# The last layer's decayed attention as a function of its own, in slots of two units

**Profiler page.** The page is one execution under the profiler, slowest core; times in us unless marked ns, Lnnn a source line. Parts: engine busy times, 40 slices in busy tenths (PEclk is TensorE's granted clock), DMA queues, the critical chain, the costliest instruction groups (busy, mean ns, idle before and its releaser), DMA issues. The chain is left out here.

```text
span 2777.6 us, 58678 instructions
## 1 busy us (share of the span) xinstructions
PE 2225.6 (80%) x16936; PEld 1417.4 (51%) x16940; DVE 2088.1 (75%) x6540; ACT 1560.3 (56%) x6701; POOL 807.5 (29%) x1100
## 2 busy tenths in 40 slices
PE   5999899989998974396508888998868888899845
PEld 2555455557775553296504444555435554466624
DVE  6888799988886767654636667888878888577677
ACT  4777566653333431053207996777447776566557
POOL 2111323300000001775676652111345554000022
PEclk9999899999998975598859998999889999999977
DMA  6300100000000013186411000000000000000000
GB/s 201 140 1 1 35 14 22 23 1 1 0 1 1 0 57 134 52 275 194 152 48 39 1 1 24 17 16 8 1 1 2 2 1 1 31 16 15 1 8 23
DMA packets 58492, 108.45 MB, mean 39 GB/s; under 512 B 11728, under 2 KB 15376, under 8 KB 58000
## 3 DMA queue, kind: packets, MB, share of 16 engines
q1 hardware_dynamic: 40848, 72.28, 7.7%
q0 software_dynamic: 8192, 16.79, 2.1%
q10 hardware_dynamic: 9216, 16.78, 1.6%
HBM read 61.77 MB, written 44.04 MB: 38 GB/s over the span
## 5 line engine op out<-in xcount | busy, mean ns | idle before, releaser
L741 ACT ACTIVATE L3a_probs<-L3a_scored,L3a_nmax 128x128 f32<-128x128 f32 x512 | 198.9, 389 | 78.0 <-POOL L3a_nmax L566 74.0
L1223 ACT ACTIVATE L0x_probs<-bank,L0x_nmax 128x128 f32<-128x128 f32 x512 | 180.1, 377 | 85.3 <-DVE L0x_nmax L1251 84.5
L1223 ACT ACTIVATE L0a_probs<-bank,L0a_nmax 128x128 f32<-128x128 f32 x512 | 180.1, 378 | 62.3 <-DVE L0a_nmax L1257 58.0
L1223 ACT ACTIVATE L2x_probs<-bank,L2x_nmax 128x128 f32<-128x128 f32 x512 | 180.2, 377 | 58.2 <-DVE L2x_nmax L1257 55.8
L2624 ACT ACTIVATE L2a_probs<-bank,L2a_nmax 128x128 f32<-128x128 f32 x512 | 180.0, 424 | 23.9 <-DVE L2a_nmax L2667 18.4
L612 PE MATMUL bank<-L3a_kmask,L3a_qT 128*128 128x512 f32 x256 | 138.1, 622 | 18.7 <-POOL L3a_kmask L584 18.5
L2541 POOL TENSOR_TENSOR L2a_vmask<-L2a_v,L2a_temperature 128x512 f32<-128x512 f32 x128 | 131.0, 1047 | 70.4 <-PE bank L2558 63.6
L2930 ACT ACTIVATE L3x_probs<-bank,L3x_nmax 128x128 f32<-128x128 f32 x256 | 91.8, 390 | 98.7 <-DVE L3x_nmax L2973 98.7
L1840 POOL DMA_INDIRECT slot_x<-L1f_xn_all,L1f_rows x128 | 124.0, 969 | 79.0 <-DVE L1f_rows L2056 40.4
L1545 ACT ACTIVATE L0f_relu<-bank 128x512 f32<-128x512 f32 x128 | 75.7, 597 | 120.5 <-PE bank L1499 120.5
L1850 POOL DMA_INDIRECT L1f_got<-slot_y,L1f_rows x128 | 123.1, 962 | 68.2 <-issue 37.5
(11 more groups left out here) (681 smaller groups left out, 6300.7 us busy)
## 6 DMA issues: line engine op xcount, KB each, us to landing
slot_x<-zeros SPq DMA_DIRECT2D x64, 256.0 KB, 3.5
L1f_x_in<-slot_x SPq DMA_DIRECT2D x64, 256.0 KB, 3.7
slot_y<-L1f_y ACTq DMA_DIRECT2D x64, 256.0 KB, 2.9
L1f_keys_w<-L_ffn_keys SPq DMA_DIRECT2D x8, 512.0 KB, 9.6
L1f_values_w<-L_ffn_values SPq DMA_DIRECT2D x8, 512.0 KB, 10.4
x_res<-x SPq DMA_DIRECT2D x4, 512.0 KB, 5.9
w_L_ffn_W<-L_ffn_W SPq DMA_DIRECT2D x2, 1024.0 KB, 6.0
L0x_ctxT<-ctx_T SPq DMA_DIRECT2D x8, 256.0 KB, 2.7
```

Of the source, the lines that this page charges most:

```text
L741: done = nc.scalar.activation(probs[:, u % 4, batch(c)], src[:, batch(c)], ACT.Exp, bias=nmax[:, b, h:h + 1], accum_out=rsum[:, b, h:h + 1])
L1223: done = nc.scalar.activation(probs[:, u % 4, batch(c)], S_BANK[j][:, batch(c)], ACT.Exp, bias=nmax[:, b, h:h + 1], accum_out=rsum[:, b, h ...
```

**Old kernel.**

| | before |
|---|---|
| profiled execution, its own time | 2779.28 us |
| its span in the profile | 2777.6 us |
| PE (TensorE matmul) busy | 2225.6 us (80%) |
| PEld (weight load) busy | 1417.4 us (51%) |
| DVE (VectorE) busy | 2088.1 us (75%) |
| ACT (ScalarE) busy | 1560.3 us (56%) |
| POOL (GpSimd) busy | 807.5 us (29%) |
| mean granted TensorE clock | 0.905 |
| L3a: first scores to last exponentials | 2062.8 to 2350.3 us |

**Task.**

```python
B, S, D = 32, 128, 128        # x is (B, S, D), float32
def _L3_attn_ref(x, W_q, W_k, W_v, W_o, W_down_kv, W_up_k, W_up_v):
    H = 16
    HD = D // H
    LAMBDA_DECAY = 0.01
    ...
    q = x @ W_q
    k = x @ W_k
    v = x @ W_v
    latent_kv = (k + v) @ W_down_kv
    k_rec = (latent_kv @ W_up_k).reshape(b, s, H, HD).transpose(0, 2, 1, 3)
    v_rec = (latent_kv @ W_up_v).reshape(b, s, H, HD).transpose(0, 2, 1, 3)
    qh = q.reshape(b, s, H, HD).transpose(0, 2, 1, 3)
    scores = jnp.einsum('bhqd,bhkd->bhqk', qh, k_rec) / math.sqrt(d)
    t = jnp.arange(s, dtype=jnp.float32)
    decay = jnp.exp(-LAMBDA_DECAY * jnp.abs(t[:, None] - t[None, :]))
    scores = scores * decay[None, None, :, :]
    attn = jax.nn.softmax(scores, axis=-1)
    out = jnp.einsum('bhqk,bhkd->bhqd', attn, v_rec)
    out = out.transpose(0, 2, 1, 3).reshape(b, s, d)
    return out @ W_o
...
    x = x + _L3_attn_ref(_layernorm(x, axis=-1), L3_attn_W_q, L3_attn_W_k, L3_attn_W_v, L3_attn_W_o, L3_attn_W_down_kv, L3_attn_W_up_k, L3_attn_W_up_v)
```

**Patch.**

`attention16`, which only the last layer still used, goes; `decay_attention` takes its place. A slot is two units. There is one tile of masked keys for a batch, which four products of 32 rows each share. TensorE scores the two units of slot k+1 before it transposes those of slot k-2; before, transposes were three units behind the scores. VectorE takes the maxima of both units of a slot and then copies out the two of slot k-2. The copy that repeats the reciprocals over the columns of a head (rrep) is done by GpSimd as an addition of zero. The parts of the next group's front are spread over slots 4 to 7, in another order.

```diff
-def attention16(p, name, w_q, w_k, w_v, w_o=None, cross=False, b_q=None, b_k=None, b_v=None, b_o=None,
-                scale=1.0, causal=False, where_mask=False, key_mask=False, decay=False):
...
+def decay_attention(p, name, w_q, w_k, w_v, w_o, scale):
...
+        kmask = t("kmask", [128, 2, PER * S])
...
+        def prepare(pool):
+            then = Chain(pool, prep_ready)
+            then(nc.gpsimd.iota(distance[:], pattern=[[1, S]], base=0, channel_multiplier=-1,
+                                allow_small_or_imprecise_dtypes=True))
+            then(nc.gpsimd.memset(vpad[:], 0.0))
+            then(nc.gpsimd.memset(zero[:], 0.0))
+            then(nc.gpsimd.memset(minus[:], -1.0))
+            then(nc.gpsimd.memset(scaled_mask[:], scale))
+            for j in range(QUADS):
+                rows = scaled_mask[32 * j:32 * j + 32, :]
+                then(nc.gpsimd.affine_select(out=rows, in_=rows, compare_op=ALU.is_ge, fill=0.0, base=0,
+                                             pattern=[[-HD, PER]], channel_multiplier=1))
+                then(nc.gpsimd.affine_select(out=rows, in_=rows, compare_op=ALU.is_ge, fill=0.0, base=HD - 1,
+                                             pattern=[[HD, PER]], channel_multiplier=-1))
...
+        STEP_IN = {4: 0, 5: 2, 6: 1, 7: 3}
...
+            @block.gpsimd
+            def _(pool):
+                def negate(g, a, k):
+
+                    b = k // 2
+                    for u in (2 * k, 2 * k + 1):
+                        heads = slice(4 * (u % 4), 4 * (u % 4) + 4)
+                        pool.wait_ge(*decayed.at(g, u + 1))
+                        nc.gpsimd.tensor_tensor(nmax[:, b, heads], rowmax[:, b, heads], minus[:], ALU.mult).then_inc(max_ready.sem, 1)
+
+                def repeated(g, a, b):
+
+
+                    pool.wait_ge(*r_steps.at(g, b + 1))
+                    nc.gpsimd.tensor_tensor(rrep[:, batch(b)].rearrange("p (h d) -> p h d", h=H),
+                                            rrec[:, b, :].unsqueeze(2).to_broadcast([128, H, HD]),
+                                            zero[:].unsqueeze(2).to_broadcast([128, H, HD]), ALU.add).then_inc(r_ready.sem, 1)
+
+                def heads_of_keys(g, a, b):
+                    nc.gpsimd.tensor_tensor(kmask[:, b % 2].rearrange("p (c k) -> p c k", c=PER),
+                                            kT[:, a, batch(b)].unsqueeze(1).to_broadcast([128, PER, S]),
+                                            scaled_mask[:].unsqueeze(2).to_broadcast([128, PER, S]),
+                                            ALU.mult).then_inc(kmask_ready.sem, 1)
+
+                def batches(g, a, steps, first, last):
+                    if steps and first:
+                        pool.wait_ge(*k_ready.at(g, 1))
+                        heads_of_keys(g, a, 0)
+                    for b in range(steps):
+                        negate(g, a, 2 * b)
+                        if not (first and b == 0):
+                            pool.wait_ge(*s_psum.at(g, 4 * b))
+                        if b + 1 < G:
+                            heads_of_keys(g, a, b + 1)
+                        elif not last:
+                            pool.wait_ge(*k_ready.at(g + 1, 1))
+                            heads_of_keys(g + 1, 1 - a, 0)
+                        negate(g, a, 2 * b + 1)
+                        if not (first and b == 0):
+                            repeated(*before(g, a, b, 1, G))
+                    if not steps:
+                        repeated(*before(g, a, 0, 1, G))
+                prepare(pool)
+                all_groups(pool, batches, G)
...
+                def scores(g, a, k, first):
+
+                    b = k // 2
+                    if k % 2 == 0:
+                        pe.wait_ge(*kmask_ready.at(g, b + 1))
+                    if k == 0:
+                        pe.wait_ge(*q_ready.at(g, 1))
+                        if first:
+                            pe.wait_ge(*v_ready.at(g, 1))
+                    if not (first and k < 2):
+                        pe.wait_ge(*decayed.at(g, 2 * k - 2))
+                    for j in quads(k):
+                        part = slice(32 * j, 32 * j + 32)
+                        mm(S_BANK[j][:], lhsT=qT[part, a, batch(b)], rhs=kmask[part, b % 2, :], start=True, stop=True,
+                           tile_position=(32 * j, 0)).then_inc(s_psum.sem, 1)
+
+                def transposes(g, a, u, first):
+                    pe.wait_ge(*p_ready.at(g, u + 1))
+                    if not (first and u < 2):
+                        pe.wait_ge(*pt_ready.at(g, u - 1))
+                    for c in range(PER):
+                        last = nc.tensor.transpose(T_BANK[u % 2][:, batch(c)], probs[:, u % 4, batch(c)], p.ident[:])
+                    last.then_inc(t_psum.sem, 1)
+
...
+                def pairs(g, a, steps, first, last):
+                    if first:
+                        for step in range(4):
+                            front(g, a, step, True)
+                        scores(g, a, 0, True)
+                    for k in range(steps or 4):
+                        if steps and k + 1 < steps:
+                            scores(g, a, k + 1, first)
+                        if (steps or k < 2) and not (first and k < 2):
+                            h, ha, hk = before(g, a, k, 2, PAIRS)
+                            transposes(h, ha, 2 * hk, first)
+                            transposes(h, ha, 2 * hk + 1, first)
+                        if k == 3 and not first:
+                            outputs(g - 1)
+                        if not last and k in STEP_IN:
+                            if k == 4:
+                                pe.wait_ge(*(v_ready.at(g, 1) if first else x_done.at(g - 1, 1)))
+                            front(g + 1, 1 - a, STEP_IN[k])
+                        if steps and k + 1 == steps and not last:
+                            scores(g + 1, 1 - a, 0, False)
+                        if k % 2 == 0 and not (first and k < 4) and (steps or k < 3):
+                            h, ha, hk = before(g, a, k, 4, PAIRS)
+                            values(h, ha, hk // 2, first)
+                        if k == 2 and not first:
+                            if steps:
+                                pe.wait_ge(*v_ready.at(g, 1))
+                            divisors(g - 1)
+                all_groups(pe, pairs, PAIRS)
...
+                        if k == 2 and not first:
+                            act.wait_ge(*rT_psum.at(g - 1, 1))
+                            nc.scalar.activation(rT[:], M_BANK[:], ACT.Copy).then_inc(rT_ready.sem, 1)
+                        if k == 4 and not last:
+                            start_of(g + 1, 1 - a)
+                        for u in (2 * k, 2 * k + 1) if steps else ():
+                            b, j = u // 4, u % 4
+                            act.wait_ge(*max_ready.at(g, u + 1))
+                            if not (first and u < 4):
+                                act.wait_ge(*t_psum.at(g, u - 3))
+                            for c in range(PER):
+                                h = 4 * j + c
+                                done = nc.scalar.activation(probs[:, u % 4, batch(c)], scored[:, u % 4, batch(c)], ACT.Exp,
+                                                            bias=nmax[:, b, h:h + 1], accum_out=rsum[:, b, h:h + 1])
+                            done.then_inc(p_ready.sem, 1)
+                norm.scalar(act)
+                prepare_decay(act)
+                all_groups(act, pairs, PAIRS)
...
+                def row_max(g, a, u, first):
+                    b, j = u // 4, u % 4
+                    dve.wait_ge(*s_psum.at(g, u + 1))
+                    if not (first and u < 4):
+                        dve.wait_ge(*p_ready.at(g, u - 3))
+                    v.memset(start[:, u:u + 1], 0.0)
+                    for c in range(PER):
+                        h = 4 * j + c
+                        done = v.tensor_tensor_reduce(out=scored[:, u % 4, batch(c)], in0=S_BANK[j][:, batch(c)], in1=decay_m[:],
+                                                      scale=1.0, scalar=-3e38, op0=ALU.mult, op1=ALU.max,
+                                                      accum_out=rowmax[:, b, h:h + 1])
+                    done.then_inc(decayed.sem, 1)
+
+                def copy_out(g, a, u, first):
+                    b, j = u // 4, u % 4
+                    dve.wait_ge(*t_psum.at(g, u + 1))
+                    if j == 0 and not (first and b < 2):
+                        dve.wait_ge(*av_psum.at(g, b - 1))
+                    v.tensor_copy(probsT[:, b % 2, j, :], T_BANK[u % 2][:]).then_inc(pt_ready.sem, 1)
+
+                def reciprocals(g, b):
+                    dve.wait_ge(*p_ready.at(g, 4 * b + 4))
+                    v.reciprocal(rrec[:, b, :], rsum[:, b, :]).then_inc(r_steps.sem, 1)
+
...
+                def pairs(g, a, steps, first, last):
+                    if first:
```

(173 more changed lines are left out.)

415 lines of the change are left out of this document (removed).

**Estimate beforehand.** VectorE was taken to bound the stage at 30.7 us per group instead of 36: 5.3 us times 8 groups, or 42 us, less 5 us for filling, draining and preparation, gave 2773 - 37 = 2736 us, range 2724 to 2754.

**Effect.** The kernel now needs 1.6% less time.

The changed kernel takes 2731.43 us (median of 4 runs, 2729.02 to 2739.43) against 2774.02 us for the kernel before in the runs that were compared with it: a ratio of 0.9843, 95% interval 0.9825 to 0.9860, or 42.6 us less. In the two profiled executions the last layer's decayed attention, from its first operation on weights on VectorE (their sum) to the first operation of the next stage, took 269.7 us after and 313.1 us before, 43.4 us less, so nearly all of the gain lies in the changed stage.

A forecast was written before the change was run, and what follows sets the result against it.

The forecast's parts named there:

- VectorE bounds the stage, at about 29.5 us of work and 30.7 us per group: Last layer's decayed attention: VectorE sets the pace, with 31.7 minus 2.25 us of work; a group takes 30.7 instead of 36.
- TensorE loses about 8 us of work per group, since products of 32 rows run side by side: Score products on TensorE: 0.56 us per unit as in stage L2x, against 1.08, about 8 us less work per group.
- GpSimd makes a quarter of the tiles of keys, and takes the repeated reciprocals over: Masked-key tiles on GpSimd: 4 us a group in place of 16, though it takes over the rrep copy.
- VectorE sheds 2.25 us a group with the copy: The rrep copy leaves VectorE: 13.5 us over six groups, 2.25 us each.
- Most of VectorE's waiting goes, 1.2 us is left: Scores a slot ahead and transposes two slots behind remove most VectorE waiting; 1.2 us of idle time stays per group.
- 5 us are lost to longer preparation, filling and draining: Allowance of 5 us set against the stage's gain for longer filling, draining and preparation.
- The gain is 37 us: Whole kernel: 5.3 us times 8 groups, or 42 us, less the 5 us allowance, leaves 37 us.
- The strongest way to end slower: half the clock throughout, about 2845 us: Lighter TensorE granted half clock: its 24 us per group become some 45, time about 2845 us; slower had chance 0.05.

**Why the prediction was right.**

The change was forecast to bring the time to 2736 us, in a range of 2724 to 2754; it came to 2731.43 us, 42.6 us less than before. The main cause is that a group of the last layer's attention fell from 36.7 to 30.7 us, because TensorE's lighter score products and the greater distance between the steps together let VectorE work nearly without waiting, and VectorE had less to do: its waiting fell from 4.5 to 1.8 us per group, its work from 32.1 to 28.9 us. Neither part does it alone. With the old products put back in the new order the kernel took 2765.9 us; with the new products in the old order 2775.3 us, no change at all, in part because TensorE's granted clock fell to 0.86 there. In groups at the full clock, where the clock has no part in it, the new order with the moved copy brought 36.7 us down to 34.1, the new products in the old order to 34.3, and both together to 29.3. Which piece of the new order does it (units in pairs, scores a slot ahead, the transposes' distance, the places of the next group's front) was not separated.

Point by point:

- *VectorE bounds the stage, at about 29.5 us of work and 30.7 us per group.* Right as a mechanism: VectorE was busy for 28.84 of 29.29 us in the group that ran at the full clock, and with the repeated reciprocals put back on it that group took 0.95 us more, as much as their four copies (0.91). The same 30.7 us per group is partly luck: the work was smaller than forecast (28.9 us) and the waiting larger (1.8), and the groups above 29.3 us were those with a stretch at half clock, which this sum left out. With the copies back on VectorE the whole kernel took 15.4 us more, twice the copies' own 7.3; the other half was not explained.
- *TensorE loses about 8 us of work per group, since products of 32 rows run side by side.* Right for the products: 0.59 us per unit instead of 1.08, 16 units to a group. TensorE's whole busy time fell by only 4.2 us per group, from 32.1 to 27.9, where 24 was forecast. The lighter load mattered more than the forecast said, where it was one of three points and the sum went by VectorE alone. With each pair of products issued twice, 28.3 us of the gain were gone and VectorE waited 26.9 us for transposes in six groups.
- *GpSimd makes a quarter of the tiles of keys, and takes the repeated reciprocals over.* Right in size: 4.2 us of tiles and 1.6 us of repeated reciprocals per group. It was the lesser relief: with GpSimd light but each pair of products issued twice, so that TensorE had about its old load, the kernel took 2759.8 us, 6 us below the one with both at their old load; their groups at the full clock took 33.0 and 34.1 us.
- *VectorE sheds 2.25 us a group with the copy.* Right as the copy's time before (13.5 us over six groups), but not as its own price: 0.56 us each was its time beside GpSimd's tiles; put back on VectorE beside fewer tiles it took 0.23 us. And VectorE's work fell by more, 3.2 us a group; part of the rest is the normalisation of the inputs, 340 ns each instead of 459.
- *Most of VectorE's waiting goes, 1.2 us is left.* It was 1.8 us on average, and 0.45 in the group at the full clock.
- *5 us are lost to longer preparation, filling and draining.* Close: eight groups at 6.0 us less would be 48 us, and the stage shrank by 43.4.
- *The gain is 37 us.* Too small by 5.6 us; this is the term that was mis-sized. The period before was read as 36 us from a stretch of 216 us taken for six groups. Cut at the same VectorE operation in each group it was 36.7 us, and 0.66 us times 8 groups is 5.3 of the 5.6 us.
- *The strongest way to end slower: half the clock throughout, about 2845 us.* The mechanism came, in small: the stage's granted clock fell from 1.00 to 0.90, in a stretch at 1.2 GHz in most groups. The five groups that had such a stretch took 31.0 us on average (29.9 to 32.5) against 29.3 for the one that had none. Four products more, their results overwritten, ahead of TensorE's wait brought the clock to 0.98 and the groups to 29.9 us. So the lower clock cost about a microsecond of each group, and the gain outweighed it. That TensorE's smaller load is what lowers the clock, as the forecast had it, is not shown: with each pair of products issued twice TensorE was busy for 200 of 210 us, and the clock was 0.90 as well.

**What to carry to other kernels.**

When two engines are near full in a ring of dependences, relieving one or lengthening the distances may show nothing by itself: here the lighter products alone brought nothing (2775.3 us) and the new order with the moved copy about a quarter of the gain (2765.9 us). So read the period of one round, cut at the same instruction each time, and the busy time of every engine in it, rather than the engine with the most idle time. And when TensorE's work is made lighter, look at the granted clock of the stage afterwards: it fell from 1.00 to 0.90 here, and to 0.86 with the lighter products in the old order, and took back some of the gain.

**What the runs showed of the hardware that had not been expected.**

**The clock falls in a stage that stays busy.** Five stretches of 2 us of the changed kernel, at the passage from one group to the next:

```profile
2144.00:2146.00 2.00, 2.00 (x22) 1.08 (x20) 1.55 (x4) 2.00 (x12) 0.40 (x1) 1.00 0.03 8
2146.00:2148.00 2.00, 0.86 (x32) 0.59 (x24) 1.59 (x17) 0.60 (x3) 0.20 (x1) 1.00 0.03 8
2148.00:2150.00 2.00, 0.37 (x2) 0.37 (x4) 2.00 (x14) 2.00 (x11) 1.19 (x2) 0.77 0.01 4
2150.00:2152.00 2.00, 2.00 (x6) 0.49 (x5) 1.14 (x13) 0.96 (x6) 0.40 (x2) 0.50 0.00 0
...
2158.00:2160.00 2.00, 2.00 (x34) 1.39 (x26) 2.00 (x13) 0.00 (x0) 0.00 (x0) 0.67 0.02 4
```

TensorE was idle from 2146.9 to 2149.6 us, waiting for a tile of keys, and towards the end of that the clock fell from 2.4 to 1.2 GHz; it stayed there for about 10 us, though TensorE was busy again. The length of the idle time alone does not tell when it falls: in the group before, 1.80 us at the same place (2117.9 to 2119.7 us) were followed by no fall; in the group after, 1.79 us (2179.5 to 2181.3 us) were followed by one at 2183.2 us, for 6.8 us. What decides it stays open. The page "TensorE: Matmul & The Clock Gate" of the Trainium skill says in Part 1 that "the default state is throttled, and activity releases the throttle"; the two levels, the fall behind the wait and the clock of 1.00 with eight added products agree with that. The run with each pair of products issued twice, in which the clock fell to 0.90 although TensorE was busy for 200 of 210 us, is not explained by it.

**A copy on VectorE waits for GpSimd.** The copy of the repeated reciprocals in the kernel before, from its timeline, beside a tile of keys:

```profile
2185.32 1.04 POOL L584 TENSOR_TENSOR L3a_kmask<-L3a_kT,L3a_scaled_mask 128x512 f32<-128x512 f32 x1
...
2185.89 0.56 DVE L803 COPY L3a_rrep<-L3a_rrec 128x128 f32<-128x128 f32 x1
```

It began at 2185.89 us and ended at 2186.45, just behind GpSimd's tile (2186.36); the same instruction takes 0.23 us where GpSimd is idle. The stage's preparation shows it at a larger size, in the kernel before:

```profile
2048.53 3.51 POOL L493 MEMSET L3a_vpad<- 128x4096 f32 x1 [5.36 <-POOLq L2690]
...
2049.18 2.90 DVE L316 TENSOR_SCALAR L3a_norm_b<-L3a_norm_b 128x32 f32<-128x32 f32 x1
```

An operation on 32 columns took 2.90 us, until GpSimd's memset was over. The Trainium skill's page "SBUF — State Buffer" says, under "Who interferes with whom", that copies and `tensor_scalar` on VectorE can enter modes that need a pair of ports shared with GpSimd, and that whoever comes second is blocked. These rows agree. So three quarters fewer tiles on GpSimd also shortened VectorE's work. The normalisation of the inputs went from 459 to 340 ns, over six groups of the kernel before and of the changed one, and took 413 ns with the four tiles put back:

```profile
L375 DVE TENSOR_SCALAR L3a_xn<-x_res,ln_scale,ln_shift 128x128 f32 x24 | 9.6, 459 | 0.0
...
L375 DVE TENSOR_SCALAR L3a_xn<-x_res,ln_scale,ln_shift 128x128 f32 x20 | 5.5, 340 | 0.0
```
